# Start of two attention stages: masks one row a transfer, keys 0 split before the masks' scratch copy, keys 1 made ahead of the maxima, five maxima on two bank pairs, far queries on GpSimd

## The chip, the cores and the metric

The kernel runs on one core of a Trainium2 chip. The metric is the device time of one execution in microseconds (us). A core has TensorE (PE, matrix products into PSUM), VectorE (DVE), ScalarE (ACT), GpSimd (POOL) and SyncE (SP, which here only issues transfers). ACT and POOL can issue transfers too. All transfers run on the same 16 DMA engines. Each engine runs its own list of instructions in order and waits on semaphores for the others.

## The reference

Two layers, one after the other, on x of shape (16, 56, 128):

```
x = x + tanh(g_xattn[0]) * attention0(layernorm(x), ctx, mask[16, 56, 1500])
x = x + tanh(g_ffn[0])   * experts0(layernorm(x))      # 8 experts, top 1, 512 hidden, gelu
x = x + tanh(g_xattn[1]) * attention1(layernorm(x), ctx, mask[56, 1500])
x = x + tanh(g_ffn[1])   * experts1(layernorm(x))      # 8 experts, top 2, residual
```

Each attention has 16 heads of width 8, 56 queries and 1500 context rows a batch, and 16 batches. The scores are q.k times a scale (negated in layer 0), plus the mask, and go through a softmax over the 1500 keys. Its output is the weighted sum of the values. Keys, values and queries are projections of the context and of the normed x; layer 0 adds biases.

## The kernel before, in words

The work of one layer L (0 or 1) is `attention(L)` and then `experts(L)`. The batch is b (0 to 15).

**Keys as stacks.** A key in float32 is written as three bf16 parts (high, middle, low: `k_hi`, `k_mid`, `k_lo`), a query likewise. Six products of parts stand for the float32 product. `act_k` (lines 849, 851) copies a projected third of a batch's keys (500 columns) out of PSUM as `k_hi` and `k_f`. GpSimd's `split` (L1167, L1170, L1172) makes middle and low. SP's `stack` (L1042) then copies the parts into `k_stack` in six transfers of 125 KB for each third. `k_stack` has three slots, and each is first filled with ones (`fill` on ACT, L1200, for slot 0; GpSimd's memset, L1179, for slots 1 and 2). Queries are split by `dve_queries` (L976, L978, L980), the near ones (batches 0 to 3) before the maxima and the far ones (batches 4 to 15) later.

**Mask row and mask check.** In layer 0 the first mask row of each batch rides in the stacks: DVE splits it in three (L1313 to L1323), it is stored in `mask_scratch` (L1154), and SP reads it back into the stack (`stack_mask`, L222). Whether all rows of a mask are the same is tested: `load_compare` (L1018) brings the masks into the space of `k_stack` slots 1 and 2 in four transfers of two rows a partition, and `compare` (L1298) tests them one after the other. `dve_flag` sets the flag that `pe_rounds` reads before it chooses its code.

**Maxima ahead.** For each batch, 12 steps of `max_scores` (L637) put scores into a pair of PSUM banks and `dve_max` (L914) takes their maximum. The maximum is folded (L921), negated, split (L934 to L941), transposed by PE (`turn_shift`, L653), copied (L877) and sent (L884) into the query stack. Only then can `scores` (L671) of this batch run, `act_batch` take the exponentials (L893) and `weigh` (L694, L698) sum the values. The maxima run 12 + 5 steps ahead of the scores. At the start (`start` in `pe_rounds`), the 12 steps of batch 0 alternate between two bank pairs, `ring` and `wide[0]`; the five steps of batch 1 that come next (`AHEAD`) use `ring` alone. Later steps go between the parts of `pe_batch`.

**Order at the start.** PE projects two thirds of batch 1's values into `wide[1]` after the flag, then runs the 12 maxima with batch 1's keys projected into the bank `aux` behind steps 4, 6 and 8, and the last third of its values behind step 10. Then come the first maximum of batch 1, `turn_shift`, and four more maxima. SP's order in layer 0: masks, stack of keys 0 third 0, context 1, mask row 0, near queries, thirds 1 and 2, context 2, masks of batch 0, mask row 1, stacks of keys 1, context 3, masks of batch 1, far queries, late weights, then `sp_batch`. Layer 1 finds keys and values of batch 0 made.

## Time and profile before

| what | value |
|---|---|
| median of 3 runs | 1069.36 us (1064.11 to 1070.03) |
| profiled execution, its own time | 1067.62 us |
| its span in the profile | 1065.8 us |
| mean granted TensorE clock | 0.944 |
| PE busy | 958.7 us (90%) |
| DVE, ACT, POOL busy | 641.7, 605.1, 384.0 us |
| DMA | 151.34 MB, mean 142 GB/s |

The span is what the hardware profiler saw between the first and the last instruction; it is 1.8 us shorter than the time of the same execution. PE's clock has two levels, 1.2 and 2.4 GHz, and the granted clock is given as a share of the higher one. A busy engine is not always a bound: what counts in a stretch is which wait ends last there.

### The profile page before, as it was taken

What the parts mean: (1) busy time and instruction counts of PE and PEld (TensorE: products, weight loads), DVE (VectorE), ACT (ScalarE), POOL (GpSimd) and SP (SyncE); (2) the same over time, 40 slices, a digit from 0 to 9 for tenths busy, and PEclk for the clock granted to TensorE, in tenths of its full rate; (3) what the DMA queues carried; (4) which work ended last, traced back from release to release, by engine and by line L of the source; (5) the groups of instructions that cost most, each with busy time, mean ns of one, the idle gap of its engine ahead of it and who ended that gap; (6) DMA issues with size and microseconds to landing.
All of it is one profiled execution on the core that took longest, in us unless ns stands there. A gap on an engine that the chain in (4) does not pass through costs nothing. (4 is left out here: it accounts for less than half of the span.)

```text
span 1065.8 us, 36132 instructions
## 1 busy us (share of the span) xinstructions
PE 958.7 (90%) x15724; PEld 605.5 (57%) x15724; DVE 641.7 (60%) x925; ACT 605.1 (57%) x868; POOL 384.0 (36%) x511
## 2 busy tenths in 40 slices
PE   4248999999999988899967699999999999969998
PEld 3124666666666666454434366666666666735554
DVE  5765666666666666354245666666666666534643
ACT  6025666667667667354323467766666666643543
POOL 2944544455445510021003255544555444000000
PEclk9567999999999999899996699999999999999999
DMA  9885666667666544334513655665456553112342
GB/s 231 184 230 146 181 182 193 173 175 195 186 176 183 162 120 110 107 114 135 151 48 103 176 153 131 161 155 142 119 143 157 145 144 90 44 30 85 102 135 84
DMA packets 123603, 151.34 MB, mean 142 GB/s; under 512 B 20688, under 2 KB 109593, under 8 KB 122994
## 3 DMA queue, kind: packets, MB, share of 16 engines
q1 hardware_dynamic: 121582, 148.35, 51.7%
q8 instruction: 127, 2.08, 0.9%
q10 hardware_dynamic: 1236, 0.45, 0.2%
q0 software_dynamic: 624, 0.17, 0.2%
q14 instruction: 34, 0.28, 0.1%
HBM read 71.32 MB, written 0.67 MB: 68 GB/s over the span
## 5 line engine op out<-in xcount | busy, mean ns | idle before, releaser
L914 DVE TENSOR_REDUCE mx<-ring 120x2 f32<-120x1000 f32 x372 | 446.2, 1199 | 234.3 <-PE ring L637 234.2
L893 ACT ACTIVATE e_sb<-wide 128x896 f32<-128x896 f32 (+1 forms) x384 | 351.9, 917 | 207.7 <-PE wide L671 176.5
L694 PE MATMUL bank<-e_sb,v_sb 128*32 128x168 f32 (+1 forms) x3072 | 191.3, 320 | 4.1 <-ACT e_sb L893 1.7
L637 PE MATMUL ring<-shared,q_all 64*56 64x500 bf16 x1488 | 154.4, 404 | 34.0 <-DVE mx L914 23.9
L671 PE MATMUL wide<-q_all,shared 64*128 64x56 bf16 x6144 | 152.6, 187 | 2.6 <-issue 1.5
L1715 DVE TENSOR_TENSOR u_all<-ffb,e_sb 128x448 f32<-128x448 f32 x128 | 77.2, 636 | 121.9 <-DMA e_sb<-gate_scratch 74.6
L595 PE MATMUL bank<-ctx_sb,w_k 128*128 128x250 f32 x364 | 132.1, 450 | 8.5 <-DMA ctx_sb<-in_ctx_t 6.0
L1167 POOL TENSOR_TENSOR k_f<-k_f,k_hi 128x500 f32<-128x500 f32 x93 | 108.7, 1169 | 67.5 <-ACT k_f L851 61.3
L671 PEld LDWEIGHTS wide<-q_all,shared 64*128 64x128 bf16 x6144 | 109.8, 96 | 35.9 <-issue 4.8
L606 PE MATMUL bank<-w_v,ctx_sb 128*128 128x128 f32 (+1 forms) x696 | 122.9, 300 | 1.4 <-ACT k_f L851 1.4
L1497 PE MATMUL wide<-u_all,w_sb 128*128 128x448 f32 x256 | 118.0, 548 | 3.7 <-DVE u_all L1715 3.7
L606 PEld LDWEIGHTS bank<-w_v,ctx_sb 128*128 128x128 f32 (+1 forms) x696 | 89.9, 188 | 40.4 <-issue 38.2
L1172 POOL TENSOR_TENSOR k_lo<-k_f,k_mid 128x500 bf16<-128x500 f32 x93 | 108.6, 1168 | 7.5
L694 PEld LDWEIGHTS bank<-e_sb,v_sb 128*32 128x32 f32 (+1 forms) x3072 | 61.1, 108 | 86.3 <-issue 58.1
L698 PE MATMUL bank<-e_sb,v_sb 128*32 128x56 f32 (+1 forms) x3072 | 109.6, 214 | 0.0
L950 POOL CAST m_part<-m_rest 120x8 bf16<-120x8 f32 x30 | 5.7, 189 | 282.4 <-DVE m_rest L926 282.4
L698 PEld LDWEIGHTS bank<-e_sb,v_sb 128*32 128x32 f32 (+1 forms) x3072 | 100.9, 111 | 10.3 <-issue 0.3
L595 PEld LDWEIGHTS bank<-ctx_sb,w_k 128*128 128x128 f32 x364 | 58.8, 201 | 52.1 <-issue 39.9
L1497 PEld LDWEIGHTS wide<-u_all,w_sb 128*128 128x128 f32 x256 | 49.3, 193 | 52.5 <-issue 50.4
L1696 ACT ACTIVATE ffb<-ring,b_sb 128x448 f32<-128x448 f32 x64 | 40.1, 633 | 67.5 <-PE ring L1487 61.9
L637 PEld LDWEIGHTS ring<-shared,q_all 64*56 64x56 bf16 x1488 | 41.7, 100 | 57.7 <-DVE mx L914 22.8
L1487 PE MATMUL ring<-xt,ffb 128*128 128x448 f32 x128 | 63.4, 582 | 10.1 <-PEq L1095 6.4
(209 smaller groups left out, 745.5 us busy)
## 6 DMA issues: line engine op xcount, KB each, us to landing
shared<-k_hi SPq DMA_DIRECT2D x288, 125.0 KB, 3.1
shared<-k_mid SPq DMA_DIRECT2D x192, 125.0 KB, 3.0
ctx_sb<-in_ctx_t SPq DMA_DIRECT2D x31, 750.0 KB, 5.3
shared<-k_lo SPq DMA_DIRECT2D x96, 125.0 KB, 3.3
mask_sb<-in_mask SPq DMA_DIRECT2D x102, 109.4 KB
ffb<-in_fw SPq DMA_DIRECT2D x32, 256.0 KB, 3.7
w_sb<-in_fw SPq DMA_DIRECT2D x32, 256.0 KB, 2.7
e_sb<-gate_scratch SPq DMA_DIRECT2D x32, 224.0 KB, 3.5
```

The lines of the kernel that those rows point to most:

```text
L595: i = nc.tensor.matmul(dst[:, MK * half:MK * half + MK], w_k[L][:, :], ctx_sb[:, b % NX, k0:k0 + MK], start=True, stop=True)
L606: i = nc.tensor.matmul(dst[0:keys(4 * f + c), P * c:P * c + P], ctx_sb[:, b % NX, k0:k0 + keys(4 * f + c)], w_v[L][:, :], start=True, stop ...
L637: m = nc.tensor.matmul(dst[64 * pp:64 * pp + S, h, 0:TK], q_all[side, 2 * i + pp, q0:q0 + S], k_stack[side, b % NK, 2 * i + pp, cols], sta ...
L671: i = nc.tensor.matmul(wide[c % 2][0:keys(c), h, S * p:S * p + S], k_stack[side, b % NK, p, CK * c:CK * c + keys(c)], q_all[side, p, q0:q0 ...
L694: nc.tensor.matmul(acc[32 * j:32 * j + 32, 0:3 * S], v_sb[0:keys(c), b % 2, c, j, 0:32], e_sb[0:keys(c), c % 3, 4 * S * j:4 * S * j + 3 * ...
L698: i = nc.tensor.matmul(acc[32 * j:32 * j + 32, 3 * S:4 * S], v_sb[0:keys(c), b % 2, c, j, 2:34], e_sb[0:keys(c), c % 3, 4 * S * j + 3 * S: ...
L893: nc.scalar.activation(e_sb[0:keys(c), c % 3, :].rearrange("k (p h q) -> k p h q", h=2, q=S), wide[c % 2][0:keys(c), :, 0:4 * TR].rearrang ...
L914: nc.vector.tensor_reduce(out=mx[0:64 + S, b % 2, n // 4, n % 4, :], in_=ring_at(k)[0:64 + S, :, 0:TK], axis=AX, op=ALU.max).then_inc(s["r ...
L1167: nc.gpsimd.tensor_tensor(k_f[:, cols], k_f[:, cols], k_part[0][:, cols], ALU.subtract)\
L1172: nc.gpsimd.tensor_tensor(k_part[2][:, cols], k_f[:, cols], k_part[1][:, cols], ALU.subtract).then_inc(s["k_lo_ready"], 1)
L1497: nc.tensor.matmul(wide[1][:, m // E, 0:HALF], w2_sb[:, m % 2, fc, :], hg_sb[n % 4], start=False, stop=n % PER_HALF == PER_HALF - 1, skip_ ...
L1715: nc.vector.tensor_tensor(hg_sb[n % 4], h_sb[:, n % 4, :], gate_b[:, m % 2, :], ALU.mult)\
```

## The change

- `load_compare` sends each pair of mask rows as two transfers of one row a partition instead of one transfer of two rows; `compare` waits for both.
- SP stacks all three thirds of keys 0 and the near queries before it waits for the mask row's store. ACT issues this store instead of GpSimd, so GpSimd splits keys 0 without waiting for it.
- DVE splits the near queries before `check_large` instead of after.
- `fill(1)` on ACT replaces one of GpSimd's two memsets; the other goes behind the far queries.
- PE starts with the first third (layer 0) or first two thirds (layer 1) of keys 1 in `wide[1]`. The remaining thirds go behind steps 4 and 6 (layer 0) or step 4 (layer 1). The first third of values 1 goes behind the 12 maxima of batch 0, the other two behind steps 1 and 3 of batch 1.
- The five maxima of batch 1 alternate between `ring` and `wide[1]`. In layer 0, `turn_shift` goes ahead of the first of them.
- The far queries are split by GpSimd (`pool_far_queries`) and not by DVE.

```diff
@@ first_vector / CONST
-            nc.vector.memset(wide[0][32:64, :, :], 0.0).then_inc(const, 1)
+            for i in range(2):
+                nc.vector.memset(wide[i][32:64, :, :], 0.0).then_inc(const, 1)
-        CONST = 9
+        CONST = 10
@@ attention
+            UP_FRONT = 1 if L == 0 else 2
+            KEYS_AT = {4: 1, 6: 2} if L == 0 else {4: 2}
@@ ring_at, max_scores, scores
-                return wide[0] if k < STEPS and k % 2 else ring
+                if k < STEPS:
+                    return (ring, wide[0])[k % 2]
+                return wide[1] if k < STEPS + AHEAD and (k - STEPS) % 2 else ring
-                if k >= STEPS:
+                if k >= STEPS + AHEAD:
                     pe.wait_ge(s["ring_done"], k)
+                elif k == STEPS + 1:
+                    pe.wait_ge(s["k_f_ready"], k_count(1, UP_FRONT - 1) + 1)
                 elif k >= 2:
                     pe.wait_ge(s["ring_done"], k - 1)
                 elif c == 1:
-                    pe.wait_ge(s["v_copied"], v_count(2))
+                    pe.wait_ge(s["ring_done"], STEPS + AHEAD - 1)
@@ pe_rounds.start
-                    for f in range(2):
-                        if f == 0 and ctx_count(1):
-                            pe.wait_ge(s["ctx_in1"], ctx_count(1))
+                    for th in range(UP_FRONT):
                         for half in range(2):
-                            v_proj(pe, 1, f, half, wide[1][:, f, :], None)
+                            k_proj(pe, 1, th, half, wide[1][:, th, :], None)
                         max_scores(pe, 0, n, masked)
-                        if n in (4, 6, 8):
-                            th = n // 2 - 2
+                        if n in KEYS_AT:
+                            th = KEYS_AT[n]
                             for half in range(2):
-                                k_proj(pe, 1, th, half, aux,
-                                       (s["k_f_ready"], k_count(1, th)) if k_count(1, th) else None)
-                        if n == 10:
-                            for half in range(2):
-                                v_proj(pe, 1, 2, half, aux, (s["k_f_ready"], k_count(2)))
-                    max_scores(pe, 1, 0, masked)
+                                k_proj(pe, 1, th, half, aux, (s["k_f_ready"], k_count(1, th)))
+                    def values(f):
+                        for half in range(2):
+                            v_proj(pe, 1, f, half, aux,
+                                   (s["v_copied"], v_count(1, f)) if f else (s["k_f_ready"], k_count(2)))
+                    values(0)
+                    if L == 1:
+                        max_scores(pe, 1, 0, masked)
                     turn_shift(pe, 0, 0).then_inc(s["shift_turned"], 1)
-                    for n in range(1, AHEAD):
+                    for n in range(L, AHEAD):
                         max_scores(pe, 1, n, masked)
+                        if n in (1, 3):
+                            values((n + 1) // 2)
@@ new function; dve_queries(dve, q_far, ...) is gone
+            def pool_far_queries(pool):
+                f, rest = q_f[:, QA:NTOK], q_rest[:, QA:NTOK]
+                pool.wait_ge(s["q_hi_ready"], 3)
+                pool.wait_ge(s["q_scaled"], 4 if L == 0 else 3)
+                nc.gpsimd.tensor_tensor(rest, f, q_far[0], ALU.subtract).then_inc(s["q_rest_ready"], 1)
+                pool.wait_ge(s["q_rest_ready"], 2)
+                nc.gpsimd.tensor_copy(q_far[1], rest).then_inc(s["q_mid_ready"], 1)
+                pool.wait_ge(s["q_mid_ready"], 2)
+                nc.gpsimd.tensor_tensor(q_far[2], rest, q_far[1], ALU.subtract).then_inc(s["q_lo_ready"], 1)
@@ load_compare; compare(r) waits for 32 instead of 16
-                sp.dma_start(mask_all[:, 2 * r:2 * r + 2, :],
-                             mask0.rearrange("b (g q) k -> (b g) q k", q=RG)[:, 2 * r:2 * r + 2, :])\
-                    .then_inc(s[f"compare_in{r}"], 16)
+                for row in (2 * r, 2 * r + 1):
+                    sp.dma_start(mask_all[:, row, :], mask0.rearrange("b (g q) k -> (b g) q k", q=RG)[:, row, :])\
+                        .then_inc(s[f"compare_in{r}"], 16)
@@ SP, layer 0
                         stack(sp, 0, 0)
                         load_ctx(sp, 1)
+                        stack(sp, 0, 1)
+                        sp.wait_ge(zeroed, 1)
+                        stack_near_q(sp)
+                        stack(sp, 0, 2)
                         sp.wait_ge(mask_out, 48)
                         stack_mask(sp, 0)
-                        sp.wait_ge(zeroed, 1)
-                        stack_near_q(sp)
-                        stack(sp, 0, 1)
-                        stack(sp, 0, 2)
@@ GpSimd
-                    if L == 0:
-                        pool.wait_ge(mr_split, 5)
-                        for i in range(3):
-                            pool.dma_start(mask_scratch[:, i, :]...).then_inc(mask_out, 16)
                     for b in range(KEYS_MADE, 2):
-                        if b == 1 and L == 0:
-                            pool.wait_ge(s["compare_reduced"], PIECES)
-                            for i in (1, 2):
-                                nc.gpsimd.memset(k_stack[:, i, :, :]..., BF16_ONES).then_inc(s["filled"], 1)
                         for th in range(TH):
                             split(b, th)
+                    pool.wait_ge(s["shift_lo_ready"], 1)
+                    pool_far_queries(pool)
+                    if L == 0:
+                        pool.wait_ge(s["compare_reduced"], PIECES)
+                        nc.gpsimd.memset(k_stack[:, 2, :, :]..., BF16_ONES).then_inc(s["filled"], 1)
@@ ACT
+                        act.wait_ge(mr_split, 5)
+                        for i in range(3):
+                            act.dma_start(mask_scratch[:, i, :]...).then_inc(mask_out, 16)
                         act.wait_ge(s["ones_kept"], 1)
                         stack_q_ones(act, slice(0, QA), s["q_ones_near"])
-                    for f in range(2):
-                        act_v(act, 1, f, wide[1][:, f, :])
+                    if L == 0:
+                        fill(1)
                     for th in range(TH):
-                        act_k(act, 1, th, aux)
-                    act_v(act, 1, 2, aux)
+                        act_k(act, 1, th, wide[1][:, th, :] if th < UP_FRONT else aux)
+                    act_v(act, 1, 0, aux)
                     nc.scalar.activation(warm[:, :], ones_f[:, 0:1], ACT.Exp)
                     act.wait_ge(s["shift_turned"], 1)
                     copy_shift(act, 0)
                     send_shift(act, 0)
+                    for f in (1, 2):
+                        act_v(act, 1, f, aux)
@@ DVE: near queries first, then the check of large values
+                    dve_queries(dve, q_near, slice(0, QA), 1, 1)
+                    if L == 0:
                         dve.wait_ge(s["first_rows_in"], 16)
                         check_large(differ, mask_first, 0)
                         dve.wait_ge(s["large_checked"], 3)
-                    dve_queries(dve, q_near, slice(0, QA), 1, 1)
-                    if L == 0:
```

## Rows read from the trace of the kernel before

**Rows 1.** Stretches: length, busy us of PE, PEld, DVE, ACT, POOL, granted clock, DMA, GB/s

```profile
20.00:45.00 25.00, 2.34 (x18) 2.09 (x17) 22.88 (x23) 1.92 (x5) 19.91 (x11) 0.61 0.98 205
...
110.00:450.00 340.00, 330.12 (x6985) 221.96 (x6982) 219.53 (x270) 227.58 (x315) 140.62 (x206) 0.99 0.60 165
```

**Rows 2.** PE's waits of the first 140 us: total, times, longest

```profile
PE bank L796 <- DVE differ L962: 20.7, 1, 20.7
...
PE ring L637 <- DMA shared<-k_lo: 6.6, 1, 6.6
```

**Rows 3.** Timeline of DVE up to the flag: start, us, what, idle before it

```profile
19.35 3.28 DVE L1298 SCALAR_TENSOR_TENSOR shared<-shared,e_sb 112x3000 f32<-112x3000 f32 x1 [7.67 <-DMA shared<-in_mask]
...
29.91 3.67 DVE L1298 SCALAR_TENSOR_TENSOR shared<-shared,e_sb 112x3000 f32<-112x3000 f32 x1
...
37.64 4.20 DVE L1298 SCALAR_TENSOR_TENSOR shared<-shared,e_sb 112x3000 f32<-112x3000 f32 x1
...
42.64 0.14 DVE L966 TENSOR_SCALAR flag<-bank 1x1 int32<-1x1 f32 x1
```

**Rows 4.** Transfers of the masks: count, first and last start, time to landing

```profile
L1018 SPq DMA_DIRECT2D shared<-in_mask x4: 571/758/987, 4.0 to 6.2; - x4
...
DMA to landing us min/median/max: 15.3/23.0/30.3
```

**Rows 5.** Short stretches, columns as in the first group

```profile
20.00:34.00 14.00, 1.52 (x14) 1.30 (x12) 13.69 (x16) 1.92 (x5) 9.12 (x6) 0.70 1.00 231
...
569.50:571.00 1.50, 0.40 (x12) 0.11 (x4) 1.43 (x2) 0.00 (x0) 0.00 (x0) 1.00 0.88 356
...
64.00:68.00 4.00, 0.00 (x0) 0.00 (x0) 1.85 (x6) 0.00 (x0) 1.51 (x2) 0.83 0.91 206
```

**Rows 6.** Timeline of GpSimd and SP in layer 0's start

```profile
24.72 3.85 POOL L1154 DMA_DIRECT2D mask_scratch<-u_all  x3 [15.21 <-DVE u_all L1323]
...
30.52 4.04 POOL L1172 TENSOR_TENSOR k_lo<-k_f,k_mid 128x500 bf16<-128x500 f32 x1
...
40.85 1.63 SPq L222 DMA_DIRECT2D shared<-mask_scratch  x2
...
46.55 10.14 POOL L1179 MEMSET shared<- 128x6000 f32 x2
```

**Rows 7.** GpSimd's split, the page's group: count, busy, mean ns of one, idle before

```profile
L1167 POOL TENSOR_TENSOR k_f<-k_f,k_hi 128x500 f32<-128x500 f32 x93 | 108.7, 1169 | 67.5 <-ACT k_f L851 61.3
```

**Rows 8.** Timeline of layer 0's maxima and first scores

```profile
48.89 1.20 DVE L914 TENSOR_REDUCE mx<-ring 120x2 f32<-120x1000 f32 x1 [5.14 <-PE ring L637]
...
63.84 0.19 DVE L921 TENSOR_REDUCE m_fold<-mx 120x8 f32<-120x24 f32 x1
...
65.85 0.17 DVE L941 TENSOR_TENSOR m_part<-m_rest,m_part 120x8 bf16<-120x8 f32 x1
...
69.16 0.63 PE L637 MATMUL ring<-shared,q_all 64*56 64x500 bf16 x4 [6.60 <-DMA shared<-k_lo]
...
77.54 0.56 PE L671 MATMUL wide<-q_all,shared 64*128 64x56 bf16 x16
```

**Rows 9.** Timeline: batch 2's first maximum in layer 0, in `pe_batch`

```profile
98.07 0.62 PE L637 MATMUL ring<-shared,q_all 64*56 64x500 bf16 x4 [2.48 <-issue]
```

**Rows 10.** Timeline of layer 1's start

```profile
564.99 3.65 PE L606 MATMUL wide<-w_v,ctx_sb 128*128 128x128 f32 x16 [1.06 <-ACT u_all L1230]
...
569.57 1.20 DVE L914 TENSOR_REDUCE mx<-ring 120x2 f32<-120x1000 f32 x1 [5.26 <-PE ring L637]
...
573.59 2.03 PE L595 MATMUL bank<-ctx_sb,w_k 128*128 128x250 f32 x4
...
586.37 0.19 DVE L921 TENSOR_REDUCE m_fold<-mx 120x8 f32<-120x24 f32 x1
...
595.12 0.56 PE L671 MATMUL wide<-q_all,shared 64*128 64x56 bf16 x16
```

**Rows 11.** A stretch after layer 0's first scores, columns as in the first group

```profile
83.00:86.00 3.00, 3.00 (x39) 1.55 (x39) 1.12 (x2) 1.83 (x3) 0.67 (x1) 0.50 0.35 91
```

More of the change, by code:

```diff
@@ L1175, in _ @@
                     for b in range(KEYS_MADE, 2):
-                        if b == 1 and L == 0:
-                            pool.wait_ge(s["compare_reduced"], PIECES)
-                            for i in (1, 2):
-                                nc.gpsimd.memset(k_stack[:, i, :, :].rearrange("p h k -> p (h k)").bitcast(F32), BF16_ONES)\
-                                    .then_inc(s["filled"], 1)
                         for th in range(TH):
                             split(b, th)
+                    pool.wait_ge(s["shift_lo_ready"], 1)
+                    pool_far_queries(pool)
+                    if L == 0:
+                        pool.wait_ge(s["compare_reduced"], PIECES)
+                        nc.gpsimd.memset(k_stack[:, 2, :, :].rearrange("p h k -> p (h k)").bitcast(F32), BF16_ONES)\
+                            .then_inc(s["filled"], 1)
                     for b in range(B):
@@ L1247, in _ @@
                             act_v(act, 0, f, (aux, bank[0], bank[1])[f])
+                        act.wait_ge(mr_split, 5)
+                        for i in range(3):
+                            act.dma_start(mask_scratch[:, i, :].rearrange("b (j k) -> b j k", j=MJ), mr_part[i])\
+                                .then_inc(mask_out, 16)
                         act.wait_ge(s["ones_kept"], 1)
                         stack_q_ones(act, slice(0, QA), s["q_ones_near"])
[L1250 to L1251 removed]
+                    if L == 0:
+                        fill(1)
                     for th in range(TH):
[L1253 to L1254 removed]
+                        act_k(act, 1, th, wide[1][:, th, :] if th < UP_FRONT else aux)
+                    act_v(act, 1, 0, aux)
                     nc.scalar.activation(warm[:, :], ones_f[:, 0:1], ACT.Exp)
@@ L1292, in compare @@
                     def compare(r):
-                        dve.wait_ge(s[f"compare_in{r}"], 16)
+                        dve.wait_ge(s[f"compare_in{r}"], 32)
                         dve.wait_ge(s["compare_in4"], 16)
```

3 lines of the change are left out of this document (removed).

## The prediction

> **What bounds the kernel now.** I read the profile in this order. First the stretches. In the body of layer 0 PE is busy 330.12 of 340 us at a granted clock of 0.99, and the change edits nothing there except a wait of the first batch. In the 25 us from 20 on PE is busy 2.34 us, with the clock at 0.61 [rows 1]. So what can be gained lies at the start of each attention. What is to be seen: the time by which the first scores (L671) come earlier is the gain, because behind them PE has almost no idle time that could swallow it.
>
> Second, PE's waits of the first 140 us. The longest is for the flag, behind DVE's test of the masks (20.7 us). The next is for the stack of keys 1 (6.6 us) [rows 2].
>
> Third, what DVE waits for. It first tests masks at 19.35 because the transfer has not landed, and sets the flag at 42.64 [rows 3]. The four mask transfers are issued at 4.0 to 6.2 and land 15.3 to 30.3 us after their issue, so the first is there at 19.3 and the last at 36.5 [rows 4]. The DMA engines are full at that time (share 1.00) but move only 231 GB/s. One context load in layer 1, with pieces of 6,000 bytes, moves 356 GB/s at a share of 0.88 [rows 5]. A two-row mask transfer has pieces of 12,000 bytes (two rows of 1500 float32, contiguous on both sides).
>
> Fourth, the timeline. The first maximum is taken at 48.89, the twelfth is folded at 63.84, the shift's last part is written at 65.85, the next maximum starts on PE at 69.16 and the first scores at 77.54 [rows 8]. Layer 1 does the same from 569.57 to 595.12 [rows 10].
>
> **Layer 0, part by part.**
>
> *Mask transfers.* They are 16 x 56 x 1500 x 4 bytes = 5.38 MB. At 231 GB/s that is 23.3 us, at 356 GB/s 15.1 us. The trace has no mask transfer with one row a piece, so I bound it by the nearest rows: 356 GB/s for pieces of 6,000 bytes, and 206 GB/s for the stacks' pieces of 1,000 bytes [rows 5]. The pieces are those of the context load in size, so I take 356. The last mask then lands 8 us earlier, at 28.3. At 206 GB/s it would be 26.1 us, 2.8 later than now. Four more issues at up to 0.99 us cost SP about 3 us between 7 and 14, when it waits for keys anyway: nothing.
>
> The Trainium skill speaks against this edit. "DMA: Bandwidth & Descriptors", in the section Bandwidth, advises batching transfers to at least 1 MiB and gives 2.0 us plus the bytes over 436 GB/s for one; taken one behind another, eight of 0.67 MB would be 28.3 us against 20.3 us for four of 1.34 MB. By it the last mask would land 8 us later and not earlier. The row of the masks (231 GB/s with 1.3 MB each) lies well below that formula, and no run so far shows the halves.
>
> *DVE's chain to the flag.* Test 0 starts when two rows are there, about 17.3 instead of 19.35, and takes 3.28 [rows 3]. What lies between tests 0 and 1 took from 22.6 to 29.91, 7.3 us. It ran beside GpSimd's issue of three transfers (3.85 us [rows 6]). Now it runs beside GpSimd's split of keys 0, which starts at about 15 because it no longer waits for the mask row. I take 7 to 8.5 us. Tests 1 to 3 took 3.67 to 4.20 beside GpSimd's split; they now have DVE alone, 3 x 3.3 = 9.9. The sum is 17.3 + 3.3 + 8 + 9.9 + 0.9 = 39.4 for the flag, against 42.64. The two engines do hold each other up: GpSimd's subtraction takes 1.17 on average [rows 7] and 4.04 beside a test [rows 6].
>
> *The queue of transfers.* Between the last mask and the first maximum must now land: keys 0 whole (18 x 125 KB), context 1, near queries (6 x 56 KB), mask row 0; 3.5 MB. SP issues all of it while masks are still moving, so the engines never starve: 9.8 us at 356 GB/s, 17 at 206 [rows 5]. Most pieces are small, but SP's issue no longer paces them, so I take 14.2 (nearer the slow end), and 1.8 for the last one to land: 28.3 + 16 = 44.3. DVE's chain gives the same: flag 39.4, the ones row issued by ACT and landed at about 44. The first maximum is taken at 45.2, against 48.89: -3.7, with bounds of 43 and 48.5. Edits with no cost: the second memset of DVE (0.9 us, before x has landed); `fill(1)` on ACT, about 42 to 47.5, which frees GpSimd of one memset of 5.07 [rows 6] in front of the split of keys 1.
>
> *Twelve maxima.* They took 14.95 us (48.89 to 63.84). Four projections stood between them, now two: 14.5, -0.4.
>
> *From there to the scores.* Shift parts 2.0 us before; GpSimd is no longer beside them: 1.4, -0.6. Then 65.85 + 0.17 to 77.54 = 11.5 us. Of these, 3.1 are the stack of keys 1, which comes late (69.16). Its chain starts now with a projection at the flag and ends before 58: gone. Five maxima on one bank pair took 8.4 us up to the scores (69.16 to 77.54). On two pairs each step is DVE's 1.2 us: 0.7 + 5 x 1.2 less the last reduction, about 5.5, and two projections of values (up to 1.85 each at the lower clock, half of [rows 10]'s 3.65) come between and may add 0.8. I take 6.3: -5.2. The sum to the first scores is 3.7 + 0.4 + 0.6 + 5.2 = 9.9: they start at 67.6.
>
> *Behind the first scores.* DVE no longer splits the far queries among the maxima: about 1 us. GpSimd does it instead, three operations of 672 columns, 4 us by [rows 7] (2.2 if as fast as DVE; 12 if held up as in [rows 6]), while it would wait for keys 2. Queued behind it are the memset of slot 2 and the split of keys 2; SP's far stack waits for it. SP ends that stack at about 68 and reaches stack 2 some 14 us earlier than now, PE needs it 11 us earlier. So the 2.48 us before 98.07 [rows 9] should go too. Layer 0: 9.9 + 1 + 2.5 = 13.4.
>
> **Layer 1.** No masks to test. Two thirds of keys cost PE 4.06 (2.03 each) instead of 3.65 for values: +0.4. Twelve maxima took 16.8 us (569.57 to 586.37) with four projections between; with one they take 14.5: -2.3. From 586.37 to the scores it took 8.75; the two bank pairs save some 2.4, but the values' projections at the lower clock, and the shift's copy, which now stands behind ACT's third of values and its table load, give back 1.3: -1.1. Layer 1: 3.0, with bounds of 1 and 5. Its 750 KB and stacks are early in any case.
>
> **Sum.** 13.4 + 3.0 = 16.4. Against the profiled execution: 1067.62 - 16.4 = 1051.2. This execution lies 1.74 under the median, so against the median it is 1053.
>
> **Rivals.**
>
> *A. The masks land no sooner* (the engines' rate is set by something else than the piece). The queue ends 8 us later, first maximum 53; two pairs of banks and early keys still give 5.8, and 2.5 and 1 behind: layer 0 gains 5.4 in sum and the whole 8.4: 1061. For it: the share is 1.00 whatever the piece [rows 4, 5]. Against it: 356 against 231.
>
> *B. Halves are slower.* 206 GB/s: last mask at 39.3, which is 11 later than forecast: 1064. For it: the smallest pieces have the lowest rate; against it: these pieces are not small. The Trainium skill's rule on batching ("DMA: Bandwidth & Descriptors", Bandwidth) is of this kind.
>
> *C. The lock between DVE and GpSimd.* Keys 0 are split under test 0 and the mask row. If each of GpSimd's nine operations holds DVE for its whole 1.17, this adds up to 4 us to the flag and eats the gain there: 1057. The order of near queries still helps.
>
> *D. The clock, slower than before.* PE's clock reads 0.50 in 83 to 86, after the first scores, with PE busy all 3.00 us, and 0.99 in the body [rows 1, 11]. From 77.54 to 95.6 PE needs 2.6 us for each of seven chunks [rows 8, 9], mostly at the lower level; I estimate half of it, 1.3 us, as what the level costs. If the new order kept it down for 8 more chunks a layer, 16 x 1.3 = 21 us are lost: 1074. It decides from 13 chunks on. Against it: the change has PE idle less, not more, and the parts behind the first scores are as they were.
>
> *E. Given back.* Keys 2, late weights or far queries stop PE somewhere in batches 0 to 3: 1060.
>
> **Chances.** Forecast 0.45, A 0.15, B 0.07, C 0.18, D 0.05, E 0.10. The range takes the first maximum's bounds (43 gives 1051, with layer 1 at its best 1049, and a stage of maxima that runs without any hold 1047) up to B: 1046 to 1064. Within 0.5% (5.3 us) is what this measurement can't tell from no change. Faster 0.87, same 0.07, slower 0.06.
>
> **What would show it.** The mask transfers' last landing near 28 (A: 36, B: 39); the flag near 39; first maximum near 45; maxima of batch 1 every 1.2 us; first scores near 67.6 and 592; no wait of 2.5 us before batch 2's first maximum; body of both layers unchanged. I am wrong if the masks' rate stays at 231 or if a new wait longer than 3 us stands in PE's list between 45 and 110.

## The result and the profile after

The changed kernel takes 1060.43 us, the median of 20 runs (1054.13 to 1066.98), beside 1067.55 us for 20 runs of the kernel before (1063.41 to 1073.57). The ratio is 0.9931, 95% interval 0.9913 to 0.9949: faster by 0.7%, or 7 us. The execution in the profile took 1057.18 us, with a span of 1055.4.

The time lies inside the forecast's range, but the gain is less than half of the 16.4 us that were forecast, and it came from another place. This table sets the landmarks against the steps of the prediction (us from the start of the span; the last two rows are lengths):

| landmark | before | after | forecast |
|---|---|---|---|
| last mask has landed | 36.5 | 35.6 | 28.3 |
| flag | 42.64 | 41.03 | 39.4 |
| first maximum of layer 0 | 48.89 | 58.13 | 45.2 |
| twelve maxima folded | 63.84 | 73.92 | 59.7 |
| first scores on PE | 77.54 | 81.53 | 67.6 |
| batch 3's first maximum (from here to layer 0's last fold it takes 283.1 in both) | 122.97 | 123.82 | 109.6 |
| layer 1: its first statistics to its ninth chunk's exponentials | 61.58 | 54.83 | 58.6 |
| the same, statistics to first maximum | 15.61 | 14.54 | 16.0 |

Layer 0 gained nothing that these two profiles can show: its body starts 0.85 us later, and experiment 2, with layer 0's code of before, lies 2.35 us away from the profile of before. Layer 1 gained 6.75 us, more than twice the forecast. The two profiles differ by 10.4 us; another 4.3 arise in layer 0's experts, which the change does not touch, and 3.1 of them in the last stretch (from 501.58 to 553.96 before). There every run below takes 2.2 to 3.2 us less than the profile of before, also the one with the code of before almost whole (experiment 12), so these belong to that one execution and not to the change.

The stretches of the kernel after, with the columns of [rows 1]; they answer to [rows 1] and [rows 5]:

```profile
20.00:34.00 14.00, 2.71 (x19) 2.49 (x17) 13.69 (x16) 2.14 (x5) 6.74 (x4) 0.62 1.02 244
...
20.00:45.00 25.00, 5.05 (x25) 3.95 (x23) 20.71 (x23) 2.14 (x5) 6.74 (x4) 0.57 1.06 239
...
110.00:450.00 340.00, 329.77 (x7001) 222.20 (x7002) 219.58 (x270) 227.66 (x315) 140.62 (x206) 0.99 0.61 166
```

The body is as it was (PE 329.77 of 340 us). The start is more crowded: the DMA engines are still full at 1.06 in the mean up to 45 us, at 239 GB/s. PE's waits of the first 140 us, as [rows 2]:

```profile
PE bank L803 <- DVE differ L973: 17.9, 1, 17.9
...
PE ring L644 <- DMA shared<-mask_scratch: 13.0, 1, 13.0
...
PE ring L644 <- issue: 3.0, 1, 3.0
```

The wait for the flag is 2.8 us shorter, and a new one of 13.0 us stands behind it: PE now waits for the mask row in the stack. The wait for the stack of keys 1 (6.6) is gone. The transfers of the masks, as [rows 4], and DVE up to the flag, as [rows 3]:

```profile
L1041 SPq DMA_DIRECT2D shared<-in_mask x8: 427/650/1227, 4.0 to 9.6; - x8
...
DMA to landing us min/median/max: 12.5/18.9/26.0
```

```profile
19.28 3.55 DVE L1322 SCALAR_TENSOR_TENSOR shared<-shared,e_sb 112x3000 f32<-112x3000 f32 x1 [7.63 <-DMA shared<-in_mask]
...
30.53 3.28 DVE L1322 SCALAR_TENSOR_TENSOR shared<-shared,e_sb 112x3000 f32<-112x3000 f32 x1
...
36.94 3.28 DVE L1322 SCALAR_TENSOR_TENSOR shared<-shared,e_sb 112x3000 f32<-112x3000 f32 x1
...
41.03 0.14 DVE L977 TENSOR_SCALAR flag<-bank 1x1 int32<-1x1 f32 x1
```

The last mask is issued at 9.6 and lands 26.0 later. The first pair is there at 19.28, when it was at 19.35 before. Now the queues of ACT, SP and GpSimd, as [rows 6] (start, length of the issue or of the work, what):

```profile
19.77 4.05 POOL L1189 TENSOR_TENSOR k_lo<-k_f,k_mid 128x500 bf16<-128x500 f32 x1
...
27.52 14.50 ACTq L1268 DMA_DIRECT2D mask_scratch<-u_all  x3
...
42.05 6.08 ACTq L1079 DMA_DIRECT2D q_all<-ones_q  x2
...
52.08 1.63 SPq L223 DMA_DIRECT2D shared<-mask_scratch  x2
...
75.20 1.46 POOL L998 TENSOR_TENSOR u_all<-u_all 128x672 f32<-128x672 f32 x1 [3.18 <-DVE m_part L952]
```

ACT issues three stores of the mask row in 14.50 us; GpSimd issued the same three in 3.85 [rows 6]. SP issues the read-back at 52.08, where it did so at 40.85. The maxima and scores of layer 0, as [rows 8] and [rows 9]:

```profile
58.13 1.20 DVE L925 TENSOR_REDUCE mx<-ring 120x2 f32<-120x1000 f32 x1 [16.55 <-PE ring L644]
...
73.92 0.19 DVE L932 TENSOR_REDUCE m_fold<-mx 120x8 f32<-120x24 f32 x1
...
75.38 0.62 PE L644 MATMUL ring<-shared,q_all 64*56 64x500 bf16 x4
...
81.53 0.38 PE L678 MATMUL wide<-q_all,shared 64*128 64x56 bf16 x16 [0.72 <-DMA q_all<-shift_sb]
...
98.80 0.40 PE L644 MATMUL ring<-shared,q_all 64*56 64x500 bf16 x4 [3.03 <-issue]
```

So of the 9.2 us by which the first maximum is late, the scores win back 5.3: from the fold to the scores it takes 7.6 instead of 13.7 us. What follows wins back another 3.1. Layer 1, as [rows 10]:

```profile
561.51 1.96 PE L598 MATMUL wide<-ctx_sb,w_k 128*128 128x250 f32 x8 [1.06 <-ACT u_all L1248]
...
565.03 1.20 DVE L925 TENSOR_REDUCE mx<-ring 120x2 f32<-120x1000 f32 x1 [4.20 <-PE ring L644]
...
579.56 0.19 DVE L932 TENSOR_REDUCE m_fold<-mx 120x8 f32<-120x24 f32 x1
...
587.70 0.39 PE L678 MATMUL wide<-q_all,shared 64*128 64x56 bf16 x16 [1.66 <-DMA q_all<-shift_sb]
```

And the clock, in four microseconds of layer 0 and five of layer 1. The first stretch starts 2.5 us behind the first scores of the kernel before and 1.5 us ahead of those of the kernel after; the second lies 4.9 and 12.3 us behind them. Before first, then after, columns as [rows 1]; they answer to [rows 11]:

```profile
80.00:84.00 4.00, 2.93 (x28) 1.14 (x30) 3.23 (x4) 0.92 (x1) 0.00 (x0) 0.50 0.70 189
600.00:605.00 5.00, 5.00 (x52) 2.49 (x52) 2.40 (x2) 2.16 (x3) 1.94 (x3) 0.50 0.50 128
```

```profile
80.00:84.00 4.00, 2.52 (x47) 1.31 (x45) 3.49 (x4) 1.68 (x4) 4.00 (x1) 1.00 1.01 212
...
600.00:605.00 5.00, 4.74 (x102) 2.89 (x104) 4.23 (x5) 4.07 (x6) 4.06 (x5) 1.00 0.63 164
```

At 600 to 605, PE is full before and nearly full after (4.74 of 5 us). Before, it is on the lower level and does 52 matmuls; after, it is on the higher one and does 102. In neither kernel does the level hold: before it is 1.00 too from 88 to 96, and from 100 to 104 it is 0.50 before and 0.59 after. Counted from layer 1's first scores, PE's rows have the length of the higher level from 10.8 us on before (605.96) and from 7.2 us on after (594.90).

### The profile page after: what moved, and what is told of

It reads as the page before. It is cut to its first block and busy times, and to the rows that moved or that the text cites. A ratio compares the mean times of both kernels' runs of the same rounds, so it can differ in the third digit from the quotient of the medians.

```text
span 1055.4 us, 36136 instructions
## 1 busy us (share of the span) xinstructions
PE 954.2 (90%) x15724; PEld 603.5 (57%) x15724; DVE 634.9 (60%) x920; ACT 610.3 (58%) x869; POOL 377.6 (36%) x513
## 3 DMA queue, kind: packets, MB, share of 16 engines
q8 instruction: 127, 2.08, 0.9%
## 5 line engine op out<-in xcount | busy, mean ns | idle before, releaser
L925 DVE TENSOR_REDUCE mx<-ring 120x2 f32<-120x1000 f32 x368 | 441.5, 1200 | 237.6 <-PE ring L644 237.5
L644 PE MATMUL ring<-shared,q_all 64*56 64x500 bf16 x1472 | 152.1, 402 | 28.0 <-DMA shared<-mask_scratch 13.0
L1184 POOL TENSOR_TENSOR k_f<-k_f,k_hi 128x500 f32<-128x500 f32 x93 | 105.8, 1137 | 74.8 <-ACT k_f L862 68.6
L598 PE MATMUL bank<-ctx_sb,w_k 128*128 128x250 f32 x352 | 125.8, 443 | 7.4 <-DMA ctx_sb<-in_ctx_t 6.0
L609 PE MATMUL bank<-w_v,ctx_sb 128*128 128x128 f32 x728 | 131.9, 308 | 0.0
L609 PEld LDWEIGHTS bank<-w_v,ctx_sb 128*128 128x128 f32 x728 | 97.6, 195 | 41.9 <-issue 40.3
L598 PEld LDWEIGHTS bank<-ctx_sb,w_k 128*128 128x128 f32 x352 | 55.5, 197 | 48.3 <-issue 39.0
L1719 ACT ACTIVATE ffb<-bank,b_sb 128x448 f32<-128x448 f32 x64 | 40.5, 635 | 54.3 <-PE bank L1510 48.7
```

Of the source, the lines that this page charges most:

```text
L598: i = nc.tensor.matmul(dst[:, MK * half:MK * half + MK], w_k[L][:, :], ctx_sb[:, b % NX, k0:k0 + MK], start=True, stop=True)
L609: i = nc.tensor.matmul(dst[0:keys(4 * f + c), P * c:P * c + P], ctx_sb[:, b % NX, k0:k0 + keys(4 * f + c)], w_v[L][:, :], start=True, stop ...
L644: m = nc.tensor.matmul(dst[64 * pp:64 * pp + S, h, 0:TK], q_all[side, 2 * i + pp, q0:q0 + S], k_stack[side, b % NK, 2 * i + pp, cols], sta ...
L925: nc.vector.tensor_reduce(out=mx[0:64 + S, b % 2, n // 4, n % 4, :], in_=ring_at(k)[0:64 + S, :, 0:TK], axis=AX, op=ALU.max).then_inc(s["r ...
L1184: nc.gpsimd.tensor_tensor(k_f[:, cols], k_f[:, cols], k_part[0][:, cols], ALU.subtract)\
```

## The experiments

Each kernel computes the whole reference. A ratio is against the kernel before, with its 95% interval; "seg. 1" is layer 1's stretch from the table (61.58 before, 54.83 after), and "body 0" the shift of batch 3's first maximum against before (+0.85 after). Both come from one profile a kernel. Nine kernels have layer 1's code just as it is after: the kernel after and experiments 1 to 7 and 10. Their seg. 1 lies between 52.6 and 56.2, so that a difference of 3 us in it shows nothing. Nor does body 0 hold all of layer 0: from there to its last fold experiments 1, 5, 6 and 8 take 4.1, 3.7, 2.2 and 1.2 us more than before (in experiment 1 the granted clock is 0.91 from 380 to 400).

**1. Who issues the store of the mask row.** The change, with the store back on GpSimd ahead of its split of keys 0.

```diff
-   act.wait_ge(mr_split, 5)          # ACT
-   for i in range(3): act.dma_start(mask_scratch...)
+   pool.wait_ge(mr_split, 5)         # GpSimd, before split(0, th)
+   for i in range(3): pool.dma_start(mask_scratch...)
```

> The changed kernel with the mask row's store issued by GpSimd again, ahead of its split of keys 0. Theory S (the store on ACT's queue is what makes layer 0's first maximum late: its three issues hold ACT for 14.5 us and SP waits for it until 52.1): the first maximum, at 58.1 in the changed kernel, comes at 50 to 54, and the whole is 3 to 6 us faster than the changed kernel, ratio to the kernel before 0.988 to 0.990. Rival Q (it is SP's queue that is late, whoever issues the store): first maximum at 57 or later, ratio 0.993 or more.

Ratio 0.9942 (0.9913 to 0.9970). The store is issued at 25.87 in 3.85 us, and the ones row takes ACT 1.66 us instead of 6.08. Even so SP comes to the read-back at 52.38, because it waits 20.2 us for GpSimd's `k_mid` in the middle of the stacks, and the first maximum is at 58.60, where rival Q has it. The issuer of the store is not by itself the cause.

**2. Layer 1 alone.** Layer 0 of before with layer 1 of after.

```diff
-   return wide[0] if k < STEPS and k % 2 else ring
+   if k < STEPS: return (ring, wide[0])[k % 2]
+   return wide[1] if L == 1 and k < STEPS + AHEAD and (k - STEPS) % 2 else ring
...
+   if L == 1: start = start_1        # two thirds of keys 1 up front, as after
```

> Layer 0 as in the kernel before, layer 1 as in the changed one. Theory: the gain of the changed kernel is all in layer 1 (6.8 us between layer 1's first statistics and its ninth chunk), and layer 0's start gives about nothing. Then this kernel is as fast as the changed one: ratio 0.9925 to 0.9945. Rival (layer 0's edits give a part of the gain that two single profiles hide, or the layer 1 difference is chance): ratio 0.996 or more.

Ratio 0.9959 (0.9936 to 0.9983); seg. 1 is 52.61 us, 9.0 less than before. So layer 1's edits hold their gain with layer 0 untouched; alone they give 4.4 us by the ratio, less than the 0.9925 to 0.9945 that were expected, with an interval (1.8 to 6.8 us) that reaches into that band. That layer 1 gives all of the change's 7 us is thus likely and not shown. Body 0 was 2.35 us early in this run, though layer 0 is that of before.

**3. Two rows a transfer.** The change with its masks in four transfers again.

```diff
-   for row in (2 * r, 2 * r + 1):
-       sp.dma_start(mask_all[:, row, :], ...[:, row, :]).then_inc(s[f"compare_in{r}"], 16)
+   sp.dma_start(mask_all[:, 2*r:2*r+2, :], ...[:, 2*r:2*r+2, :]).then_inc(s[f"compare_in{r}"], 16)
```

> The changed kernel with two mask rows a transfer again. Theory N (the masks move at the same 240 GB/s with one row or two a piece): last mask lands at 35 to 37, ratio within 0.002 of the changed kernel's 0.993. Rival P (smaller pieces helped a little, others get their turn sooner): the last mask lands later by 1 us or more, first maximum later, ratio 0.994 to 0.997.

Ratio 1.0004 (0.9974 to 1.0033). From 20 to 34 us 232 GB/s move where the change has 244; the first maximum is at 61.66, 3.5 us later, and body 0 at +5.9. The last mask lands at 37.6 instead of 35.6. Both expectations had less of a loss. The intervals of this kernel and of the change lie apart: one row a transfer does help, by 0.7% of the time, but with a rate nowhere near 356.

**4. The mask row split first.** Experiment 1, and DVE splits the mask row before its first test. The store no longer holds anything.

```diff
+   <the nine DVE operations of the mask row's split>
    compare(0)
-   <the same nine>
```

> The changed kernel with the mask row split by DVE ahead of its first test (DVE is idle from 11.7 to 19.3 there) and stored by GpSimd ahead of its split of keys 0. Theory S: the row is in its scratch before 35, SP never waits for it, and the first maximum comes at 47 to 51, where the queue of stacks and near queries ends; 7 to 10 us faster than the changed kernel, ratio 0.984 to 0.987. Rival Q (SP's full queue decides alone): the first maximum stays at 55 or later, ratio 0.990 or more.

Ratio 0.9953 (0.9928 to 0.9979). SP issues the read-back at 45.71 without waiting for the store; the first maximum is still at 57.38, not at 47 to 51:

```profile
PE ring L644 <- DMA shared<-mask_scratch: 10.7, 1, 10.7
```

It is 11 us from the issue of the read-back to PE's start. The read-back stands behind the stacks of thirds 1 and 2, and the DMA engines are full (share 1.12 from 36 to 48): this is the backlog of transfers itself.

**5. SP's old order.** The change with SP's mask row and near queries ahead of thirds 1 and 2.

```diff
    stack(sp, 0, 0); load_ctx(sp, 1)
+   sp.wait_ge(mask_out, 48); stack_mask(sp, 0)
+   sp.wait_ge(zeroed, 1); stack_near_q(sp)
    stack(sp, 0, 1)
-   sp.wait_ge(zeroed, 1); stack_near_q(sp)
    stack(sp, 0, 2)
-   sp.wait_ge(mask_out, 48); stack_mask(sp, 0)
```

> The changed kernel with SP's order of the kernel before: the mask row's read-back and the near queries ahead of thirds 1 and 2 of keys 0. Theory Q (the read-back is issued behind 12 stack transfers and a context, and the queue is served in order, so the first maximum waits for all of them): first maximum at 49 to 53 instead of 58, first scores at 71 to 75, layer 0's start up to batch 1's first chunk 2 to 5 us shorter than in the changed kernel. Rival S (ACT's store alone is slow): first maximum stays at 57 or later.

Ratio 0.9997 (0.9974 to 1.0019). Now SP stands still for the store, and everything behind it with it, while the DMA engines have little to do (share 0.10 from 44 to 48):

```profile
SPq L223 <- DMA mask_scratch<-u_all: 22.5, 1, 22.5
```

The first maximum comes at 56.42, between the two expectations, and a wait of 7.2 us appears ahead of batch 2's first maximum (body 0 at +7.2). The old order is no cure while ACT's store is late.

**6. Both.** Experiment 4, with near queries and mask row ahead of thirds 1 and 2.

```diff
    stack(sp, 0, 0); load_ctx(sp, 1)
+   stack_near_q(sp); sp.wait_ge(mask_out, 48); stack_mask(sp, 0)
    stack(sp, 0, 1)
-   stack_near_q(sp)
    stack(sp, 0, 2)
-   sp.wait_ge(mask_out, 48); stack_mask(sp, 0)
```

> The mask row split ahead of the first test and stored by GpSimd, and SP sends near queries and the row's read-back ahead of thirds 1 and 2. Theory Q: first maximum at 46 to 49 (the run with the early store but the late read-back had 57.4), first scores at 68 to 71, the whole 5 to 9 us faster than the changed kernel, ratio to the kernel before 0.984 to 0.989. Rival (the queue is full whatever the order): first maximum at 52 or later, ratio 0.992 or more.

Ratio 0.9902 (0.9868 to 0.9935). SP in this kernel:

```profile
29.02 11.56 SPq L1089 DMA_DIRECT2D q_all<-e_sb  x6
...
41.78 1.64 SPq L223 DMA_DIRECT2D shared<-mask_scratch  x2
```

From 29.02 to 41.78 SP waits for no semaphore to speak of (1.1 us for the store), yet six near-query transfers take it 11.56 us to issue. The flag comes at 43.61, and PE's last wait ahead of the first maximum is for the ones row (4.2 us), which ACT issues at 44.19. The first maximum, expected at 46 to 49, is at 55.02. What was won then comes back as a 6.3 us wait for the shift ahead of the first scores. In every order of the new kernel tried so far the first maximum is at 55 us or later. Only layer 0 as it was before has it sooner, at 48.89 (48.16 in experiment 2), and its masks too are on 112 partitions.

**7. Masks on 128 partitions.** Experiment 6, with seven rows on each of 128 partitions instead of eight on 112: the same 5.38 MB, the same 6,000-byte pieces. DVE's last test then has one row instead of two.

```diff
-   RG = 8
+   RG = 7
-   mask_all = early[0:TR, 0:RG * S2]
+   mask_all = early[:, 0:RG * S2]
-   for row in (2 * r, 2 * r + 1):
+   for row in range(2 * r, min(2 * r + 2, RG)):
```

> As the run with the early row, with the masks spread over 128 partitions of 7 rows instead of 112 of 8. Theory R (the masks' 240 GB/s comes from 112 partitions; a context load with 128 partitions and the same 6,000-byte pieces moves 356): in the stretch from 12 to 26 the rate is 300 GB/s or more, the last mask lands near 29 instead of 36, and the first maximum comes at 42 to 45, ratio 0.978 to 0.984. Rival M (the rate is the memory's for these rows, or that of the queues together): rate 220 to 250, last mask at 35 to 37, same time as the run with the early row.

Ratio 0.9817 (0.9787 to 0.9847), 1048.81 us. In a stretch where nearly all traffic is masks, kernel after and then this one (columns as [rows 1], the last is GB/s):

```profile
14.00:18.00 4.00, 2.60 (x4) 1.40 (x5) 0.00 (x0) 4.00 (x9) 2.93 (x4) 0.56 1.04 236
```

```profile
14.00:18.00 4.00, 0.00 (x0) 0.00 (x0) 1.42 (x5) 3.27 (x9) 0.00 (x0) 0.53 0.98 372
```

The share of time in which the DMA engines are busy is about 1.0 in both; what they move in it is 236 in one and 372 GB/s in the other. The flag comes at 38.12, and the start of the maxima and the scores is:

```profile
46.98 0.63 PE L644 MATMUL ring<-shared,q_all 64*56 64x500 bf16 x4 [5.43 <-DMA q_all<-ones_q]
...
71.28 0.38 PE L678 MATMUL wide<-q_all,shared 64*128 64x56 bf16 x16 [0.95 <-DMA q_all<-shift_sb]
```

The first maximum, at 47.66, is later than the 42 to 45 that were expected; the time is as expected. Body 0 is at -10.5, 9.8 us earlier than in experiment 6. The shorter last test is in this gain (2.63 us; two rows beside GpSimd take 4.20); experiment 10 keeps it and takes the rate away.

**8. One bank pair.** The change with all five maxima of batch 1 on `ring`.

```diff
-   return wide[1] if k < STEPS + AHEAD and (k - STEPS) % 2 else ring
+   return ring
```

> The changed kernel with the five maxima of batch 1 on one bank pair again; only that is undone. Theory B (the two pairs are what shortens the stretch from the fold to the first scores): from layer 1's fold to its first exponential, 8.6 us in the changed kernel, becomes 10.5 to 12. Rival V (the values between the maxima and the shift's way set it): 9.5 or less.

Ratio 0.9963 (0.9941 to 0.9986). In layer 1 the way from the fold to the first exponentials is 8.90 us (8.57 after), the rival's case: the second pair is worth 0.3 there, and seg. 1 is 54.68, no longer than after. In layer 0 the way from the twelfth maximum to the first exponentials is 12.8 (9.26 after, 15.5 before), 3.6 us, of which 0.9 are the last projection of values at the lower clock (2.08 instead of 1.15); but body 0 ends only 0.7 later than in the change.

**9. Far queries on DVE.** The change with the far split back among DVE's work, behind the five maxima.

```diff
-   pool.wait_ge(s["shift_lo_ready"], 1); pool_far_queries(pool)
...
    for n in range(AHEAD): dve_max(dve, 1, n)
+   dve_queries(dve, q_far, slice(QA, NTOK), 3, 2)
```

> The changed kernel with the far queries split by DVE behind the five maxima again; only that is undone. Theory: DVE's 2.2 us among the maxima hold the second chunk in both layers: from layer 1's first exponential to its fourth, 7.7 us in the changed kernel, becomes 9 to 10, layer 0's likewise, 1.5 to 3 us slower in all. Rival (GpSimd's share is free either way and the clock sets the chunks): 8.2 or less, no difference.

Ratio 1.0033 (1.0014 to 1.0051): 1.0% slower than the change. In DVE's list the three operations stand between the maxima:

```profile
85.55 0.85 DVE L987 TENSOR_TENSOR u_all<-u_all 128x672 f32<-128x672 f32 x1
...
86.43 0.51 DVE L989 CAST u_all<-u_all 128x672 bf16<-128x672 f32 x1
...
86.97 0.86 DVE L991 TENSOR_TENSOR u_all<-u_all 128x672 bf16<-128x672 f32 x1
```

That is 2.2 us of work. Yet layer 0's first exponentials come 3.0 us later behind the fold, its first four chunks take 10.24 us instead of 6.18, and body 0 is 6.1 us later than in the change. But the edit moves something else as well: GpSimd's memset of slot 2 stood behind the far queries (78.94 after) and now starts earlier, and beside it DVE's first operation on the shift takes 2.95 us instead of 0.17:

```profile
71.74 5.10 POOL L1197 MEMSET shared<- 128x6000 f32 x1
...
73.92 2.95 DVE L937 TENSOR_SCALAR m_rest<-m_fold 120x8 f32<-120x8 f32 x1
```

So 2.8 of the 6.1 us are the memset's. PE's clock is part of the rest:

```profile
88.00:92.00 4.00, 3.00 (x38) 1.64 (x38) 2.14 (x2) 1.21 (x2) 0.00 (x0) 0.50 0.55 150
```

It is back at the lower level from 88 to 92, where it is 1.00 in the change. In layer 1, which has no memset there, nothing is lost: the same four chunks take 8.23 instead of 7.72 us, but the way from the fold to the first exponentials is 0.6 shorter, and seg. 1 is 54.70 (54.83 after). So this run does not show what 2.2 us of DVE's time are worth.

**10. 112 and 16.** Experiment 7 with each row sent as two transfers, partitions 0 to 111 and 112 to 127. Rows, addresses and pieces are those of experiment 7; only the number of partitions of a transfer goes back.

```diff
+   for p in (slice(0, TR), slice(TR, P)):
-   sp.dma_start(mask_all[:, row, :], ...[:, row, :])
+       sp.dma_start(mask_all[p, row, :], ...[p, row, :])
```

> As the run with 128 partitions, the same rows and places, but each row's transfer cut in one for partitions 0 to 111 and one for 112 to 127. Theory K (a transfer over 112 partitions gives each of the 16 engines seven, and that is what is slow, not the rows' pitch in memory): the rate from 14 to 18 falls from 372 GB/s to 220 to 290. Rival M (the pitch of 42,000 instead of 48,000 bytes is what helped): it stays above 330.

Ratio 0.9923 (0.9891 to 0.9955), from three runs. The same stretch:

```profile
14.00:18.00 4.00, 2.59 (x14) 1.88 (x15) 1.72 (x5) 4.00 (x9) 1.24 (x1) 1.00 1.00 233
```

233 GB/s: the rate falls back entirely, the first maximum to 52.51. It is the partition count of the transfer, not the distance between rows in memory, that sets the rate. The edit also makes 14 transfers of 7; from four to eight the rate did not fall (experiment 3), and beyond that it is not tested. The tests on DVE are those of experiment 7, and the median is 11.9 us above it: the gain there is the rate's and not the shorter test's.

**11. The exponentials' table loaded earlier.** Experiment 7 with ACT's table load ahead of the copy of values 1, third 0.

```diff
+   nc.scalar.activation(warm[:, :], ones_f[:, 0:1], ACT.Exp)
    act_v(act, 1, 0, aux)
-   nc.scalar.activation(warm[:, :], ones_f[:, 0:1], ACT.Exp)
```

> As the run with 128 partitions, with ACT's first exponential (and layer 1's table load of 1.28 us with it) ahead of batch 1's first third of values. Theory: it then lies in ACT's idle time, the shift is sent 1.4 us sooner, and PE's wait for it in layer 1 (1.7 us) goes: from layer 1's first statistics to its ninth chunk 1 to 2 us less than in the changed kernel's 54.8, ratio to the kernel before 0.979 to 0.983. Rival: another wait takes its place, 54.5 or more.

Ratio 0.9832 (0.9806 to 0.9859). PE's wait for the shift in layer 1 is 0.5 us instead of 2.0 (experiment 7) and seg. 1 is 52.99 (55.00 in experiment 7). Kernels with one and the same layer 1 differ by as much in seg. 1, and in the whole time this can't be told from experiment 7: what the earlier load is worth stays open.

**12. The kernel before on 128 partitions.** Nothing but the mask layout, and two rows a transfer kept, so pieces of 12,000 bytes.

```diff
-   RG = 8
+   RG = 7
-   sp.dma_start(mask_all[:, 2 * r:2 * r + 2, :], ...)
+   end = min(2 * r + 2, RG)
+   sp.dma_start(mask_all[:, 2 * r:end, :], ...)
```

> The kernel before, with only the masks spread over 128 partitions of 7 rows (two rows a transfer, so pieces of 12,000 bytes, as before). Theory R: the rate in the stretch from 14 to 18 is 350 GB/s or more, the last mask lands at 26 to 30, the flag comes at 36 to 39 instead of 42.6, the first scores at 70 to 74 instead of 77.5; 4 to 8 us faster than before, ratio 0.992 to 0.996. Rival Z (it needs the one-row pieces too): rate under 300 GB/s, ratio 0.997 or more.

Ratio 0.9946 (0.9923 to 0.9969), with no other edit:

```profile
14.00:18.00 4.00, 2.53 (x4) 1.34 (x5) 0.00 (x0) 4.00 (x9) 0.00 (x0) 0.69 0.95 342
```

The expectation had 350 or more in this stretch. In the 14 us from 12 on it is 375 GB/s (242 before, 362 in experiment 7). So 12,000-byte pieces are as fast as 6,000-byte ones once 128 partitions take part. The flag is at 39.85, 2.8 us earlier, of which 1.6 are the shorter last test (2.63 instead of 4.20). The first maximum is at 45.49, earlier than with all the edits of experiment 7, body 0 at -6.84, seg. 1 unchanged at 61.24. One constant gives about what the whole change gave.

## Why the prediction was right or wrong

**The masks' rate: wrong, and the first step to fail.** The prediction took 356 GB/s from a context load because the pieces are of the same size. The rate stayed at 236 to 244, as rival A's premise has it. The context load differs from the mask transfer in a second way, which the profile's shapes show and which I did not weigh: 128 partitions against 112. Experiments 7, 10 and 12 separate the two: from 14 to 18 and from 12 to 26, 128 partitions move 342 to 375 GB/s with either piece, 112 partitions 209 to 257 with either. What inside the DMA engines makes the difference stays open. The Trainium skill bears on it in two places. "SBUF — State Buffer", Door 1, says that the rate goes by how many of 16 ports the partitions reach. By its table, partitions 0 to 111 reach all 16, four of them half; an estimate from it, with the fullest port as the limit, is 7/8 of the rate. This case measured 0.63 to 0.65 (236 to 372, 242 to 375), so something else limits it. "DMA: Bandwidth & Descriptors", The descriptor swizzle, adds that in a transfer over 128 partitions each engine writes one port. No run here shows which engine wrote which port. The trace goes against its rule on batching as the prediction used it: halves of 0.67 MB were not slower than 1.34 MB (experiment 3). The formula of 2.0 us plus the bytes over 436 GB/s stands in that page's section "Anatomy of one DMA — SWDGE (gpsimd) path" and was fitted on one transfer issued by GpSimd; these are several in one queue, issued by SP.

**The queue of transfers: wrong, and the dearest.** The prediction had the first maximum at 45.2, 16.9 us behind the last mask, with the queue's end and the flag's ones row landing together. It came at 58.13, 22.5 us behind the last mask. The masks were late, and the mask row was later still.

The masks held the DMA engines until 35.6, 7.3 us more than forecast. The stacks behind them were then moved at about the forecast's pace: the engines are full up to 48 (share 1.14 from 44 to 48), where the forecast had 44.3. But the mask row was not there yet, and the engines ran empty waiting for it:

```profile
48.00:52.00 4.00, 0.00 (x0) 0.00 (x0) 0.00 (x0) 3.82 (x1) 0.00 (x0) 0.50 0.30 69
```

```profile
SPq L223 <- DMA mask_scratch<-u_all: 7.7, 1, 7.7
```

The store of the mask row is issued by ACT up to 42.02 and landed only when SP went on, at 52.08; PE started 5.4 us later. My bound at 206 GB/s counted the bytes, not that issuing itself is held: SP's near queries took 5.86 us for six, ACT's three stores 14.50 us, the ones row 6.08 and not 1.66 (experiment 1). `fill(1)`, which I put at 42, so started at 48.18. The step "SP's issue no longer paces them" is the sentence that failed: SP's wait for the store, and ACT's slow issue of it, paced the last transfer.

Behind this stands a second limit of nearly the same height. Where the store is early (experiments 4 and 6), the engines stay full up to the first maximum (share 1.11 from 48 to 52 in experiment 4), and it is the row or the ones row that is late behind the stacks. Where only SP's order is the old one (5), they idle instead (0.10 from 44 to 48). So moving the store alone (1), the split too (4), or SP's order alone (5) left the first maximum at 56 to 59 us, both together (6) gave 55.0, and 128 partitions 47.7 (7).

The masks' rate explains why nothing was won here, not why 9.2 us were lost, for the kernel before has the same rate. Before, SP issued thirds 1 and 2 only from 46.48 on, and the engines had room when the first maximum's own transfers came. Before, then after:

```profile
36.00:48.00 12.00, 3.81 (x18) 3.77 (x18) 7.19 (x8) 0.59 (x1) 11.71 (x7) 0.50 0.76 160
```

```profile
36.00:48.00 12.00, 2.35 (x6) 1.46 (x6) 5.02 (x8) 0.00 (x0) 0.00 (x0) 0.50 1.11 231
```

Its near queries landed 2.6 us after their issue, the new kernel's 9.9. How the 9.2 us divide between the two limits no run shows.

**The flag: half of the size.** It came 1.6 us earlier, not 3.2. The tests do have DVE alone now (3.28 each) and run back to back, and 7.7 us lie between tests 0 and 1 as forecast (8). What is missing is the first pair of rows, forecast at 17.3 and there at 19.28. Rival C's hold is in the trace: GpSimd's subtraction takes 4.05 us beside test 0, and five operations of the mask row's split take 4.60 us in sum beside GpSimd's split, 1.71 before. But what followed up to test 1, held in part beside GpSimd's issue of the store before, takes 3.1 instead of 5.6 us, nearly as much, so it decided nothing.

**Maxima and scores of layer 0: the maxima wrong in sign, the rest right in size.** From the first maximum to the fold it took 15.8 (forecast 14.5; 14.95 before): 0.8 later instead of 0.4 earlier, with the clock at the lower level. The shift took 1.0 instead of 1.4, and from its last part to the scores 6.6 (forecast 6.5). Experiment 8 puts up to 3.6 us of this stage on the second bank pair.

**Behind layer 0's first scores: size about right, cause wrong.** Forecast 3.5, measured 3.1. But the wait ahead of batch 2's first maximum did not go: it grew from 2.48 to 3.03. Two things differ there: DVE is free of the far queries, and the clock is 1.00 from 80 to 96, where before it is 0.50 up to 84 and 0.61 from 84 to 88. How much each gives is not settled: experiment 9's 6.1 us hold both and the memset.

**Layer 1: mis-sized.** Forecast 3.0 with bounds of 1 and 5, measured 6.75. By terms: the start 1.1 earlier instead of 0.4 later (the two thirds of keys take PE 1.96 us where values took 3.65; the prediction priced a third at 2.03 by a row at the lower clock, and these run at the higher one); the maxima 2.3 as forecast; up to the scores 0.6 and to the first exponentials 0.8 (forecast 1.1); behind them 2.6, for which the sum had no term. The first three terms, 4.1 together, are firm: from layer 1's first statistics to its first exponentials the nine kernels with this code take 37.5 to 38.3 us, those with the code of before 41.75 and 42.6 (before, experiment 12). The 2.6 are not: from the first to the ninth exponentials the nine take 15.0 to 18.4 us and the two 19.8 and 18.6. In these profiles the stretch is short where the clock is at the higher level early. Neither the far queries on GpSimd nor the second bank pair is shown to give a part of it, for with each taken back (experiments 9 and 8) seg. 1 stays at 54.7.

**The total.** 7 us against a forecast of 16.4; 1060 lies inside the range of 1046 to 1064, by luck and not by the mechanism. Both signs by which the prediction called itself wrong came: the masks' rate stayed, and a new wait of 13.0 us stands in PE's list at 57.45. What happened is none of the cases whole: rival A's cause with a larger price, its gain of 5.4 us in layer 0 turned into a loss of 0.85, and a layer 1 with 3.7 us more. That rival A's 1061 was met is two errors that cancel.

## What to carry to other kernels

Before a rate is carried from one transfer to another, compare the partition counts as well as the piece size: here 112 against 128 partitions cost a third of the rate and, in the kernel before, about as much time as a seven-part reordering won. Work moved forward can fill DMA engines that had room, and what is needed first then lands late: for the last transfer ahead of a deadline count what stands ahead of it, and also when it can be issued and who issues it. An order that cures one of the two limits can leave the other. Look at the granted clock behind the point where a sum ends: here a stretch with the same code took 15.0 to 18.4 us in nine kernels, the short times where the clock rose early. And when an edit is taken back for a test, look at what moves with it: one memset made up 2.8 of the 6.1 us that experiment 9 would have put on the far queries.

## What was not expected of the hardware

- While the masks load over 112 partitions 209 to 257 GB/s move, and over 128 partitions 342 to 375, with the DMA share at about 1.0 in both. A full share says nothing of the rate.
- Issuing a transfer from ACT or SP takes longer while the DMA engines are backlogged: three stores took ACT 14.50 us, six near-query transfers took SP 5.86 (after), 11.56 (experiment 6) and 3.80 (experiment 5, when the masks had landed). GpSimd issued the same three stores in 3.85 us with the share at 1.00 too.
- The granted clock of PE behind the first scores differs between kernels with the same code there: with layer 0's code of before it is 0.50 from 80 to 84 and 0.61 from 84 to 88 in the profile of before, and 0.68 and 1.00 in experiment 2.
